# Four layer normalisations per image computed on POOL instead of VectorE

### Which function is being tuned?

```
h = tokens(x)                                       # 4 x 256 x 192, ends in norm @ head_w + head_b
h = h + attention(_layernorm(h))                    # normalisation "an", 12 heads of 16
z = _layernorm(h)                                   # normalisation "z"
out = h + ffn(z)

# ffn(x), with x = z:
e  = gelu(_ln(x, r_ln_g, r_ln_b) @ r_in_w.T + r_in_b)   # router; both _ln of x share "zn"
xa = _ln(x, ln1_g, ln1_b)
...                                                     # router bits, 12-head attention -> o
h  = x + bits[:, :, 0:1] * o
xf = _ln(h, ln2_g, ln2_b)                               # normalisation "hn"
ff = gelu(xf @ fc1_w.T + fc1_b) @ fc2_w.T + fc2_b
out = h + bits[:, :, 1:2] * ff
out = out + selected(low_rank(out))

def _layernorm(x): return (x - mean(x)) / sqrt(var(x) + eps)
```

### What was edited?

The steps an, zn and hn leave VectorE's list, and z keeps only its moments. POOL computes the normalisation right after the reciprocal root, inside its own steps head, a1.o, z and a2.o, and counts a semaphore of its own, which TensorE, POOL's bias addition and VectorE's step z wait for. The normalisations of the layers (n1, n2, nf) stay on VectorE. All other steps keep their order.

```
-NORM_OF = numbers(DVE_ORDER, ("n1", "n2", "nf", "an", "z", "zn", "hn"))
+NORM_OF = numbers(DVE_ORDER, ("n1", "n2", "nf"))
+PNORM_OF = numbers(POOL_ORDER, ("head", "a1.o", "z", "a2.o"))
...
@@ POOL, behind the reciprocal root
                                             ALU.pow).then_inc(ln_rstd, 1)
+                    if (part, i) in PNORM_OF:
+                        dst, src = {"head": (nrm, hs), "a1.o": (zs, hs), "z": (nrm, zs), "a2.o": (nrm, os_)}[part]
+                        pool.wait_ge(ln_rstd, k)
+                        for t in range(TPB * b, TPB * (b + 1)):
+                            last = nc.gpsimd.tensor_scalar(dst[:, t, :], src[:, t, :], moments[:, t, 0:1],
+                                                           rstd[:, t:t + 1], ALU.subtract, ALU.mult)
+                        last.then_inc(pnormed, 1)
...
                 elif part == "an":
-                    pool.wait_ge(normed, NORM_OF["an", b])
+                    pool.wait_ge(pnormed, PNORM_OF["head", b])
...
@@ VectorE
-                elif part == "an":
-                    normalise("head", b, b, nrm, hs)
...
                 elif part == "z":
-                    normalise("a1.o", b, b, zs, hs)
-                    dve.wait_ge(normed, NORM_OF["z", b])
+                    dve.wait_ge(pnormed, PNORM_OF["a1.o", b])
                     norm_stats("z", b, b, zs[:, tiles(b), :], nothing)
-                elif part == "zn":
-                    normalise("z", b, b, nrm, zs)
...
-                elif part == "hn":
-                    normalise("a2.o", b, b, nrm, os_)
...
@@ TensorE
                 elif part == "a1.xT":
-                    pe.wait_ge(normed, NORM_OF["an", b])
+                    pe.wait_ge(pnormed, PNORM_OF["head", b])
                 elif part == "a2.zT":
-                    pe.wait_ge(normed, NORM_OF["zn", b])
+                    pe.wait_ge(pnormed, PNORM_OF["z", b])
...
                 elif part == "hT":
-                    pe.wait_ge(normed, NORM_OF["hn", b])
+                    pe.wait_ge(pnormed, PNORM_OF["a2.o", b])
```

More of the change, by code:

```diff
@@ L134 @@
 ln2T:2 ff2:1 q:4 ctxw:3 n1:5 ff2:2 wf:1 k:5 n1:6 qsum:4 att:3 ctx:4 ln1T:6 q:5 n2:3 ctxw:4 qsum:5 k:6 att:4 ctx:5
[L135 to L148, removed]
+ln2T:3 q:6 n2:4 ctxw:5 att:5 n2:5 qsum:6 ff2:3 n1:7 ff2:4 nf:0 ln1T:7 ctx:6 ff2:5 head:0 ctxw:6 nf:1 att:6 k:7 n2:6
@@ new lines @@
+head:1 at.qk:0 ln2T:6 q:7 qsum:7 at.v:0 at.s:0:0 at.qk:1 at.s:0:1 at.s:0:2 ff2:6 ctx:7 at.s:0:3 ctxw:7 at.v:1 nf:2
+scale:0:0 at.s:0:4 at.s:0:5 at.pv:0:0 scale:0:1 at.s:1:0 head:2 scale:0:2 att:7 at.pv:0:1 at.pv:0:2 at.s:1:1 at.s:1:2
+n2:7 a1.o:0 at.s:1:3 scale:1:0 z:0 at.pv:1:0 at.qk:2 at.s:1:4 at.v:2 scale:1:1 a2.zT:0 ln2T:7 at.s:1:5 scale:1:2
+at.qk:3 ff2:7 at.s:2:0 at.pv:1:1 at.pv:1:2 at.s:2:1 at.s:2:2 at.s:2:3 nf:3 scale:2:0 a1.o:1 at.s:2:4 at.s:2:5
+scale:2:1 a2.m:0:0 z:1 a2.m:0:1 head:3 a2.m:0:2 at.pv:2:0 a2.m:0:3 a2.m:0:4 a2.m:0:5 scale:2:2 nm:0 a2.mT:0 at.pv:2:1
@@ new lines @@
+at.qk:4 at.pv:2:2 at.v:3 a2.zT:1 a1.o:2 a2.e:0 z:2 a2.rg:0 a2.e:1 at.v:4 at.qk:5 at.v:5 a2.zT:2 at.s:4:0 a2.rg:1
+at.pv:3:0 at.s:4:1 at.pv:3:1 at.s:4:2 at.pv:3:2 at.s:4:3 at.s:4:4 at.s:4:5 at.qk:6 a2.m:1:0 scale:4:0 a2.cT:0
+scale:4:1 a2.e:2 a2.m:1:1 a2.m:1:2 scale:4:2 a2.m:1:3 at.pv:4:0 at.pv:4:1 at.pv:4:2 a2.m:1:4 a2.m:1:5 a2.rg:2 nm:1
+a1.o:3 a2.mT:1 a2.m:2:0 z:3 a2.m:2:1 at.v:6 a2.m:2:2 a2.m:2:3 at.pv:5:0 a2.zT:3 a2.m:2:4 a2.m:2:5 nm:2 a2.mT:2 at.qk:7
+a2.r4:0 a2.e:3 at.pv:5:1 a2.o:0 a2.r4:1 at.v:7 at.pv:5:2 a2.cT:1 at.pv:6:0 at.pv:6:1 a2.rg:3 a2.m:3:0 at.pv:6:2
@@ L149 @@
+a2.m:3:1 a2.m:3:2 a2.m:3:3 a2.m:3:4 a2.m:3:5 nm:3 a2.cT:2 a2.mT:3 fc2:0 a2.r4:2 a2.o:1 a2.o:2 at.pv:7:0 at.pv:7:1
+a2.r4:3 at.pv:7:2 a2.cT:3 down:0 a2.o:3 fc2:1 fc2:2 fc2:3 down:1 up:0 down:2 down:3 up:1 up:2 up:3
 """
@@ L366, in build @@
         half_set, ctxT_zeroed, av_zeroed = sem("half_set"), sem("ctxT_zeroed"), sem("av_zeroed")
-        ln_stats, ln_moments, ln_eps, ln_rstd, normed = (
-            sem(n) for n in ("ln_stats", "ln_moments", "ln_eps", "ln_rstd", "normed"))
+        ln_stats, ln_moments, ln_eps, ln_rstd, normed, pnormed = (
+            sem(n) for n in ("ln_stats", "ln_moments", "ln_eps", "ln_rstd", "normed", "pnormed"))
         attbias_added, ffbias_added = sem("attbias_added"), sem("ffbias_added")
```

### What does the profiler show before the change?

The page is one execution under the profiler, slowest core; times in us unless marked ns, Lnnn a source line. Parts: engine busy times, 40 slices in busy tenths (PEclk is TensorE's granted clock), DMA queues, the critical chain, the costliest instruction groups (busy, mean ns, idle before and its releaser), DMA issues.

```text
span 375.5 us, 6970 instructions
## 1 busy us (share of the span) xinstructions
PE 335.9 (89%) x2488; PEld 266.9 (71%) x2488; DVE 240.2 (64%) x585; ACT 223.7 (60%) x500; POOL 92.1 (25%) x161
## 2 busy tenths in 40 slices
PE   7989999999999978879887579987879999999996
PEld 5437588988888966766565447855556778699996
DVE  0036679866795777679975895785997593724122
ACT  1033658976858628797694944988256844853212
POOL 0023422743562673312321010300010000302020
PEclk9999999999999999989989997997899999999999
DMA  7999430000000000331032701440400400000002
GB/s 252 406 422 337 125 113 2 2 2 0 2 3 0 3 2 16 110 99 31 1 103 66 210 4 26 105 119 10 127 4 5 127 2 3 2 2 0 2 0 84
DMA packets 10892, 27.47 MB, mean 73 GB/s; under 512 B 2260, under 2 KB 4172, under 8 KB 10348
## 3 DMA queue, kind: packets, MB, share of 16 engines
q1 hardware_dynamic: 9564, 25.05, 21.2%
q10 hardware_dynamic: 1296, 1.99, 1.5%
HBM read 16.69 MB, written 0.79 MB: 47 GB/s over the span
## 4 chain that ended last, share of the span: by engine, by line
PE 55%; DVE 15%; ACT 11%; issue 7%; DMA 6%; SPq 3%; POOL 2%; ACTq 0%; DVEq 0%
PE psum L1053 9%; PE psum L1070 6%; PE psum L1332 6%; DMA room<-im 5%; PE psum L1079 5%; DVE smax L907 5%; PE psum L1340 4%; PE psum L1091 4%; ACT room L700 3%; PE psum L1270 3%; PE psum L1110 3%; PE psum L1062 3%; PE psum L1189 2%; SPq L443 2%; PE psum L1163 2%
## 5 line engine op out<-in xcount | busy, mean ns | idle before, releaser
L907 DVE TENSOR_REDUCE smax<-psum 128x4 f32<-128x1024 f32 x48 | 57.2, 1215 | 8.4 <-PE psum L1091 8.3
L1053 PE MATMUL psum<-parts 128*128 128x256 f32 (+1 forms) x288 | 51.7, 328 | 2.2 <-POOL parts L477 0.8
L466 POOL TENSOR_TENSOR vareps<-moments,epsilon 128x2 f32<-128x2 f32 x36 | 7.5, 208 | 188.4 <-DVE moments L768 188.2
L1053 PEld LDWEIGHTS psum<-parts 128*128 128x128 f32 x288 | 41.2, 189 | 7.8 <-issue 2.5
L700 ACT ACTIVATE room<-psum,smax 128x256 f32<-128x256 f32 x96 | 44.1, 505 | 1.5 <-DVE smax L907 1.5
L1091 PE MATMUL psum<-parts 64*128 64x256 f32 x288 | 32.1, 320 | 13.1 <-ACT room L700 7.2
L1091 PEld LDWEIGHTS psum<-parts 64*128 64x128 f32 x288 | 21.9, 190 | 26.8 <-issue 25.5
L1110 PE MATMUL psum<-room 128*128 128x512 f32 x64 | 29.0, 600 | 1.8 <-DMA room<-im 1.8
L1070 PE MATMUL psum<-room,a_w 96*128 96x256 f32 x96 | 28.8, 462 | 1.9 <-ACT room L670 1.3
L1070 PEld LDWEIGHTS psum<-room,a_w 96*128 96x128 f32 x96 | 21.6, 232 | 7.1 <-ACT room L670 1.8
L469 POOL TENSOR_TENSOR rstd<-vareps,minushalf 128x2 f32<-128x2 f32 x36 | 25.4, 705 | 2.8
(11 more groups left out here) (160 smaller groups left out, 692.6 us busy)
## 6 DMA issues: line engine op xcount, KB each, us to landing
parts<-parts SPq DMA_DIRECT2D x96, 96.0 KB, 2.3
room<-im SPq DMA_DIRECT2D x8, 512.0 KB, 9.2
room<-im SPq DMA_DIRECT2D x4, 1024.0 KB, 21.3
room<-wl SPq DMA_DIRECT2D x2, 768.0 KB, 11.4
lw<-wl SPq DMA_DIRECT2D x4, 256.0 KB, 17.6
a_w<-w_a SPq DMA_DIRECT2D x2, 432.0 KB, 18.3
out<-os SPq DMA_DIRECT2D x4, 192.0 KB, 1.9
rowp<-rows ACTq DMA_DIRECT2D x1, 578.0 KB, 17.4
```

Of the source, the lines that this page charges most:

```text
L907: nc.vector.tensor_reduce(smax[:, q, u % 2, 4 * (u // 2):4 * (u // 2) + 4].rearrange("p (x r) -> p r x", x=2), slot(part, k).rearrange("p ...
L1053: last = mm(out_, stationary(x), moving(y), start=(n == 0), stop=(n == 2))
```

### How fast was the old version?

| | before |
|---|---|
| median of 3 runs | 376.16 us (376.01 to 379.33) |
| profiled execution | 377.28 us |
| its span | 375.5 us |
| TensorE matmul busy | 335.9 us (89%) |
| VectorE busy | 240.2 us (64%) |
| ScalarE busy | 223.7 us (60%) |
| POOL busy | 92.1 us (25%) |
| chain that ended last | PE 55%, DVE 15%, ACT 11%, issue 7%, DMA 6%, SPq 3%, POOL 2% |

### Faster or slower?

The edit cost 2.2% of the run time.

The kernel became slower: 385.85 us (382.47 to 391.16, 4 runs) against 377.06 us before in the same comparison. The ratio is 1.022, with a 95% interval from 1.017 to 1.028. Medians here are of all runs, while the ratios leave out executions in a disturbed state.

The account below looks back on a forecast made before the run. VectorE and TensorE were taken to share the limit where the change acts, TensorE alone from 330 us. 376.2 - 2.7 (VectorE's queue) + 0.8 (longer normalisations, later moments) = 374.3 us, range 371.0 to 378.0.

Parts of the forecast that it names:

- What sets the end: VectorE and TensorE share the limit where the change acts; from 330 us TensorE is busy all of the time.
- The size of POOL's tile: Normalisation on POOL: estimated 0.5 to 0.6 us for a 128x192 tile, 1.1 us for an image.
- The serial path of z: Around image 2, z's normalisations take 1.33 and 1.05 us on VectorE, about 1.1 on POOL: some tenths gained or lost.
- image 1 has slack: VectorE reaches image 1's second normalisation of z only at 226.6 us, 10 us after the first; POOL finishes earlier.
- all costs together: 0.8 us set against the gain, for longer normalisations and for POOL's later head and attention moments.
- The gain behind VectorE's queue: Up to 310 us about 8 us leave VectorE; a third, 2.7 us, is gained by what stood behind them.
- The rival that was named: POOL's tile takes 1 us or more, delaying root and transposition 2 us per image: about 381 us; slower over 1%: 0.13.

### Why was the prediction wrong?

**What sets the end.** That VectorE and TensorE share the limit in the middle of the tail, and that TensorE alone has it at the end, was right. From image 0's moments for hn on, the rest of the span is 80.6 us before and after, and 80.5 to 80.7 us in the trace of every other kernel; no part of the loss lies there.

**The size of POOL's tile: the step that failed.** The prediction took 0.5 to 0.6 us for a 128x192 tile, half of POOL's addition of two 128x384 operands. Measured were 1.01 to 1.05 us, and 2.0 us for an image where VectorE usually took 0.66. This is the main cause of the outcome, a loss of 2.2% (385.85 against 377.06 us). When POOL normalised only half of the columns, at 0.69 to 0.71 us for a tile, with the other half cleared once at the start and everything else as changed, the kernel took 376.5 us and the loss was gone (ratio 0.998, 0.994 to 1.002, against 1.022). A nearer row stood in the trace of the kernel before, POOL's tensor-scalar on 96x384 at 1169 ns, but half of that would have misled as well. The form here takes both its scalars from memory, per partition, and no POOL row of before had that. The Trainium skill, "GPSIMD Engine Reference", section 4.1, puts POOL about twice as slow as VectorE for operations with two inputs and roughly at line rate for those with one; this case measured 1012 against 372 ns with one tensor input, 2.7 times, and for this form the measurement decides.

**The serial path of z.** The prediction had it gain or lose some tenths, because both engines seemed to need about 1.1 us for an image. With 2.0 us it lost 1.8 us at image 2, from its moments to the transposition (5.5 to 7.3 us). With z's normalisations of images 2 and 3 back on VectorE the ratio was 1.005; with only these four on POOL it was 1.010. Four of the sixteen thus carry between nearly half and about three quarters of the loss; there TensorE runs out of other work between the steps and waits. That image 1 has slack was right for its transposition, to which TensorE came at 230.12 us without a wait. But the other twelve were not free: image 1's moments for z came 2.7 us later than before (215.47 against 212.79 us), and the ratio of 1.005 with only these twelve on POOL, about 1.8 us, is just clear of 1. The prediction had 0.8 us for all costs together.

**What a wait costs TensorE: left out of the sum.** The prediction priced a delay by its length. After the 2.1 us that TensorE waited for image 2, its granted clock was 0.56 to 0.58 for 8 us, where it had been 1.00. The steps up to the scores took 6.2 instead of 3.25 us. With matmuls on constants in the two waits the clock stayed at 1.00 behind both and POOL's latency was the same; then 5.1 of the 7.6 us lost around the two images came back (3.0 of 4.8 and 2.1 of 2.8). At image 2 the clock thus cost more than the wait itself, 3.0 us behind 2.1 us. At image 3 this is less sure: with z's normalisations back on VectorE the same part still took 22.5 us against 21.0 before. In whole-kernel times its share is less certain: the same filler gave a ratio of 1.017 against 1.025, about 2.8 us, with intervals that overlap.

**The gain behind VectorE's queue.** VectorE did get 11.1 us less to do, and 2.7 us were hoped for. No gain was seen. VectorE waits 6.0 us for POOL in its step z, where it had waited 0.6 us for the reciprocal root before, and 4.8 us longer for scores. Even with POOL's tile at 0.7 us the kernel only came level, so that whatever is gained in the queue is about as large as what 0.7 us for a tile still costs. The two were not told apart.

**The rival that was named.** A tile of 1 us or more, which the prediction priced at about 381 us, is what happened. That POOL then delays the transposition was right, and the price too small. It counted 2 us of latency for each of four images and took off 2.7 us of gain. Measured were 1.8 us of latency at image 2, no gain that can be told, and the clock, for which it had nothing.

### What carries over to other kernels?

Work moved to an engine that has time to spare still pays that engine's latency at every hand-over on the path: look for a row of the very same form, and where there is none, give the duration a range of two to one before you build a sum on it. Work that leaves a busy engine's queue can be worth nothing if that engine then waits in order for its result, as VectorE did here. And where TensorE is the engine kept waiting, look at the granted clock behind the wait, for it can cost more than the wait itself. And before a stretch is called free of loss because two traces reach its end together, look at the clock in both: here a fallen clock in the one trace of before hid 2.6 us.

### What did the runs show of the hardware?

POOL's tensor-scalar with two per-partition scalars took 0.69 us on 96 columns and 1.01 us on 192, from which I estimate 0.37 us fixed and 3.4 ns for each column (the difference of 0.32 us over 96 columns; two sizes only). It is as dear for 192 columns as POOL's tensor-tensor for 384 (999 ns).

A wait of 2.1 us at image 2, with TensorE busy at full clock ahead of it, had a fallen clock behind it in three traces of three (0.56 after the change, 0.50 in the second trace of it and, with only four normalisations on POOL, 0.64). Behind waits of 0.29, 0.32 and 0.80 us at the same place, and with the wait filled with matmuls on constants in two traces, it was 1.00. The length alone does not tell: in the kernel before, TensorE waited 2.09 us for ScalarE up to 208.45 us, and its clock was 1.00 from 200 to 220 us. The granted clock also goes loosely with the whole-kernel time from one execution to the next: the unchanged kernel took 375.1 us at a mean of 0.976 and 380.4 at 0.959, but also 376.1 at 0.963.
